# Dispatch of a mixture of experts: a root taken one tile later, row buffers filled ahead, the last shared experts at the end

## What was changed

The first transposes are put ahead of the wait for the output weights and bias. For batches 0 and 1, row buffer 3 is filled ahead of `normalise_x` of the batch after next, and `root_of_x` comes after the third tile's scatters and not the second's. For the last batch the shared experts' part on ScalarE comes after the fourth fill and not the second.

```diff
@@ tensor
+                turn_o(0)
                 pe.wait_ge(out_in, 32)
-                turn_o(0)
                 project(0)
@@ scalar
                 for b in range(B):
                     for q in range(NQ):
-                        fill(b, q)
+                        if q < 3 or b + 2 >= B:
+                            fill(b, q)
                         if q == 0 and b + 2 < B:
                             keep_oT(b + 2)
-                        if q == 1:
+                        if q == (1 if b < B - 1 else 3):
                             shared(b)
                             if b + 1 < B:
                                 exponential(b + 1)
                             if b + 2 < B:
                                 normalise_y(b + 2)
                         if q == 2 and b + 2 < B:
+                            fill(b, 3)
                             normalise_x(b + 2)
                             keep_hT(b + 2)
@@ gpsimd
                         scatter(b, q)
                         if q == 0 and b + 2 < B:
                             root_of_y(b + 2)
-                        if q == 1 and b + 2 < B:
+                        if q == 2 and b + 2 < B:
                             root_of_x(b + 2)
```

## The program it belongs to

```python
x = x + _layernorm(_L0_attn_ref(_layernorm(x), ...))
x = x + _layernorm(_L0_ffn_ref(_layernorm(x), Wr, br, W1, W2, Ws1, Ws2))
x = x + _layernorm(_L1_attn_ref(_layernorm(x), ...))
x = x + _layernorm(_L1_ffn_ref(_layernorm(x), ...))

def _L0_ffn_ref(hidden, Wr, br, W1, W2, Ws1, Ws2):
    s = sigmoid(xf @ Wr.T + br)                 # 32 scores a token
    # the best 4 of 8 groups by the sum of their two best, then the best 6 experts
    idx, w = ...                                # weights normalised, times 2.5
    routed = sum over chosen e of w_e * (square(relu(xf @ W1[e].T)) @ W2[e].T)
    shared = square(relu(hidden @ Ws1.T)) @ Ws2.T
    return shared + routed
```

## Baseline

| | |
|---|---|
| time, median of 3 runs | 2297.33 us (2293.14 to 2299.01) |
| the profiled execution's own time | 2294.93 us |
| its span, first to last instruction | 2293.2 us |
| mean granted TensorE clock | 0.875 of full speed |
| busy PE, DVE, ACT, POOL | 1778.8, 1446.0, 1098.5, 882.6 us |
| scatter, L1389 on POOL | 96 indirect DMAs, 100.9 us busy, 46.1 us idle before them |
| a scatter's issue, median; to its landing, median | 960 ns; 2.7 us |
| first load of the next stage, L1606 | at 504.45 us |

### One profiled run, no edit

The page is one execution under the profiler, slowest core; times in us unless marked ns, Lnnn a source line. Parts: engine busy times, 40 slices in busy tenths (PEclk is TensorE's granted clock), DMA queues, the critical chain, the costliest instruction groups (busy, mean ns, idle before and its releaser), DMA issues. The chain is left out here.

```text
span 2293.2 us, 38722 instructions
## 1 busy us (share of the span) xinstructions
PE 1778.8 (78%) x11186; PEld 1339.9 (58%) x11186; DVE 1446.0 (63%) x3103; ACT 1098.5 (48%) x2502; POOL 882.6 (38%) x980
## 2 busy tenths in 40 slices
PE   5799865329983268998588699999979849999970
PEld 2455443227772143333466567777769849999970
DVE  5567355714444758883778477777755358888855
ACT  1166533316662215884100067777755347777740
POOL 2134316737775610001255477777741410000015
PEclk9789767659997587998799899999999869999995
DMA  4423123456664354662244512232337154565523
GB/s 129 138 73 86 27 98 111 165 193 178 180 180 156 118 189 121 186 179 75 85 116 120 174 64 102 91 114 91 112 128 236 63 228 187 215 227 199 202 88 97
DMA packets 155388, 316.60 MB, mean 138 GB/s; under 512 B 22975, under 2 KB 83911, under 8 KB 149648
## 3 DMA queue, kind: packets, MB, share of 16 engines
q1 hardware_dynamic: 136064, 272.43, 35.9%
q0 software_dynamic: 15264, 34.00, 4.2%
q10 hardware_dynamic: 3968, 9.05, 1.3%
HBM read 200.69 MB, written 130.42 MB: 144 GB/s over the span
## 5 line engine op out<-in xcount | busy, mean ns | idle before, releaser
L565 POOL TENSOR_SCALAR d_att_probs<-d_att_probs,d_att_rinv 128x128 f32<-128x128 f32 (+3 forms) x256 | 276.4, 1085 | 115.8 <-DVE d_att_rinv L576 114.8
L463 PE MATMUL wide<-d_att_k,d_att_q 128*128 128x128 f32 (+3 forms) x512 | 182.3, 439 | 16.0 <-DMA d_att_k<-k_dram 16.0
L2461 PE MATMUL wide<-e_moe_hT_high,e_moe_w_high 128*128 128x256 f32 x644 | 183.1, 284 | 11.5 <-DVE e_moe_w_low L2531 11.5
L516 ACT ACTIVATE d_att_probs<-wide,d_att_nmax 128x128 f32<-128x128 f32 (+3 forms) x256 | 136.4, 533 | 112.3 <-DVE d_att_nmax L571 112.3
L1743 POOL DMA_INDIRECT y_rows<-b_moe_y,b_moe_dest x158 | 155.6, 985 | 73.6 <-issue 34.7
L2594 POOL DMA_INDIRECT e_out_got<-y_slots,e_pos x32 | 32.0, 1000 | 392.7 <-PEq L2588 383.5
L2461 PE MATMUL wide<-e_moe_hT_high,e_moe_w_low 128*128 128x256 f32 x644 | 183.0, 284 | 0.0
L2461 PE MATMUL wide<-e_moe_hT_low,e_moe_w_high 128*128 128x256 f32 x644 | 183.0, 284 | 0.0
L935 DVE TENSOR_REDUCE c_att_rmax<-wide 128x2 f32<-128x1024 f32 x128 | 152.6, 1221 | 22.7 <-PE wide L710 22.1
L2531 DVE TENSOR_TENSOR e_moe_w_low<-e_moe_w,e_moe_w_high 128x768 fp32r<-128x768 f32 x161 | 151.4, 955 | 19.3 <-ACT e_moe_w_high L2491 16.7
L849 ACT ACTIVATE c_att_probs<-bank 128x512 f32<-128x512 f32 x256 | 135.1, 597 | 43.3 <-PE bank L751 43.1
(11 more groups left out here) (413 smaller groups left out, 5400.9 us busy)
## 6 DMA issues: line engine op xcount, KB each, us to landing
e_moe_w<-in_e_w SPq DMA_DIRECT2D x23, 2688.0 KB, 9.7
b_moe_h<-h_rows SPq DMA_DIRECT2D x79, 264.0 KB, 2.9
h_slots<-c_att_zero SPq DMA_DIRECT2D x16, 1280.0 KB, 6.0
q_dram<-d_in_rot SPq DMA_DIRECT2D x64, 256.0 KB, 3.5
d_att_q<-q_dram SPq DMA_DIRECT2D x16, 1024.0 KB, 5.1
o_dram<-d_att_o SPq DMA_DIRECT2D x64, 256.0 KB, 2.0
d_out_oT<-o_dram SPq DMA_DIRECT2D x32, 512.0 KB, 5.7
b_out_got<-y_rows SPq DMA_DIRECT2D x16, 768.0 KB, 6.0
```

The lines of the kernel that those rows point to most:

```text
L463: nc.tensor.matmul(stile[qt], qs[s][:, u, qt * P:(qt + 1) * P], ks[s][:, 0, 0:w], start=True, stop=False)
L516: nc.scalar.activation(probs[j % 2][:, qt, 0:width[qt]], stile[qt], ACT.Exp, bias=nmax[:, j, qt:qt + 1], accum_out=rsum[:, j, qt:qt + 1]). ...
L565: g.tensor_scalar(tile, tile, rinv[:, j, qt:qt + 1], None, ALU.mult).then_inc(scaled, 1)
L2461: mm = nc.tensor.matmul(ph[f % 4][:, i * SLOTS:(i + 1) * SLOTS], up[x][:, k, i, f * P:(f + 1) * P], hT[s][y][:, k, :], start=(n == 0), sto ...
```

## On the chip

Run time stayed within half a per cent, down by 0.25%.

| | before | after |
|---|---|---|
| time, median of 8 runs each | 2296.99 us (2292.77 to 2299.01) | 2290.46 us (2286.32 to 2293.92) |
| the profiled execution's own time | 2294.93 us | 2293.10 us |
| its span | 2293.2 us | 2291.4 us |
| dispatch stage, its first DMA to the next stage's first load | 504.45 - 282.23 = 222.2 us | 502.54 - 281.53 = 221.0 us |

The ratio is 0.9975, with a 95% interval of 0.9964 to 0.9987: 5.7 us faster, between 3.0 and 8.3. The two profiled executions lie only 1.8 us apart; 1.2 us of that is in the stage and 0.7 us ahead of it.

What follows compares the result with a forecast made beforehand. The prediction took the dispatch stage as bound by GpSimd's scatters and a loop per batch, and ended by ScalarE's pads. Head -2 plus middle 5.6 made about +3.5 us, 2301 us, between 2295 and 2306.

Steps and rivals of the forecast that it cites:

- What ends the stage: Dispatch stage's end: ScalarE's sixteen pad writes, over at 495.34, end it, 3.6 us after the last scatter at 491.7.
- The end of the change: Dispatch stage's end: GpSimd's 5.19 us wait for the last rows is removed, but lies beside the end and gains nothing.
- The middle of the change: Batches 0 and 1: scatters filling GpSimd's idle time delay the next root by 2.8 us each, 5.6 us lost in all.
- The head: Dispatch stage's start: first transposes skip the bias wait, projection starts 2.6 us earlier; counted as 2 for a lower clock.
- The other side: Last batch's scatters set the stage's end; filled GpSimd waits and earlier head give some 12 us, 2285 us; over 0.3% faster: 0.08.
- the loop's 5.6: Loop per batch through root, router and shared expert: roots late by 2.8 us in each of two batches, 5.6 us in all.

Runs made afterwards that it cites:

- the kernel before with 24 and 8 pads: The kernel before the change, with 24 of the 32 pads on SyncE and 8 on ScalarE instead of 16 and 16: ratio 0.9991, 2292.93 us.
- the changed kernel with 24 and 8 pads: The changed kernel, with 24 of the 32 pads on SyncE and 8 on ScalarE: 2289.98 us, ratio 0.9978 to the kernel before the change.

## Looking back

### Why the prediction was wrong

The change was forecast as 3.5 us slower; it is 5.7 us faster (3.0 to 8.3). Taken step by step:

**What ends the stage.** The prediction held that ScalarE's pad writes end the stage, 3.6 us behind the last scatter, so that GpSimd's wait of 5.19 us for the last rows "lies beside the end". This is the step that failed. The prediction compared when the last pad (495.34 us) and the last scatter (491.7 us) had been issued, and not when SyncE and GpSimd could leave the stage. The pads had landed at 498.3; the last scatter landed at 495.4, but GpSimd then drained for 7.9 us, until 503.5, and only then did the next stage begin. The later of the two was GpSimd, by 5.2 us. On the scatter's landing the Trainium skill, "Perfetto Trace Analysis", section "DMA Instruction — SWDGE (GPSIMD)", says that such a DMA is reported as ended when its descriptors are made, not when its data has moved; the trace agrees, with 3.7 us between the end of the last scatter's row and GpSimd's branch.

**The end of the change.** Removing GpSimd's last wait was counted as nothing. With the last batch's shared experts moved behind the fills and nothing else changed, the kernel took 2286.71 us against 2294.58, a ratio of 0.9965: 8.0 us faster (5.0 to 11.0), with the stage 4.8 us shorter and GpSimd's drain starting 4.9 us sooner. That is the main cause of the gain. That the pads were no limit before is shown from the other side too: with a quarter of all pads moved from ScalarE to SyncE, so that they were over 12.8 us before the end, the kernel before took 0.9991 of its time (0.9979 to 1.0003), and the next stage still began right behind GpSimd's drain.

**The middle of the change.** With row buffer 3 filled ahead and the root taken a tile later, the forecast was a loss of 2.8 us in each of two batches, since the root now waits for six scatters whose rows come at 357, and TensorE takes its work in order. This was right: with this part alone the roots came 3.1 and 6.4 us late and the kernel was 4.4 us slower (2.1 to 6.7; 6.7 us in its stage). With only this part left out of the change, the ratio fell from 0.9975 to 0.9951. So filling GpSimd's idle time here costs about 5 us of what the other two parts give.

**The head.** For the first transposes put ahead of the wait two microseconds were forecast, with a slower projection behind a longer pause. With that alone the kernel was 3.0 us faster (1.1 to 5.0), 1.9 us of them in its stage; in the changed kernel's trace the projection began 2.7 us sooner and took 6.73 us against 5.39, more of it at a granted clock of 0.50, so that 1.4 us were left, where 2 were counted. The step holds. That the pause is what held the clock down was not tried.

**The other side.** The prediction's strongest way to a faster kernel was GpSimd setting the end, worth 12 us by filling all three of its waits (8.78 + 6.16 + 5.19 less 8 us; with the head's 2 us, which it names too, that adds up to 14). GpSimd did set the end, but only the last wait was worth anything, because the first two lie ahead of a root that the loop needs. And the pads, which had landed 5.2 us ahead of the end of GpSimd's drain, cap what an earlier drain can give.

**The sum, once more.** With both ways to the end in it, GpSimd's drain would end earlier by the head's 2 us and the 5.2 us wait and later by the loop's 5.6, and the pads, 3.5 us later at 498.3 + 3.5 = 501.8, would end the stage, 1.8 us earlier than 503.6. Measured from the stage's start, the pads of the changed kernel landed 3.8 us later than before (219.9 against 216.1) and did end the stage, which is 1.2 us shorter. So the pads did move nearly as forecast; what was wrong is the end that they were measured against.

The timed gain of 5.7 us is larger than these 1.2. By their times the three parts alone, end, middle and head, add up to -8.0 + 4.4 - 3.0 = -6.6 us, near the whole; by the stage's length in their single traces they add up to -4.8 + 6.7 - 1.9 = 0. What makes up the 4.5 us between 1.2 and 5.7 is left open. It was not seen in the stage: a second trace, of the changed kernel with a quarter of the pads moved, has a stage of 220.4 us, 0.6 us from the first. The attention stage ahead of it, which no kernel here changes, took from 184.2 to 189.7 us from barrier to barrier in the eight profiled executions, and less with a higher granted clock. Three of the four kernels with the early transposes had it near 184 us and three of the four without near 190; the other two, one of them the changed kernel, had 186.5 and 186.6. Eight traces do not show whether that is chance.

The stretch of the attention stage (stretch, its length, busy us of PE, PEld, DVE, ACT and POOL with counts, granted clock, DMA share, GB/s), before, where it took 189.7 us:

```profile
92.00:278.00 186.00, 180.32 (x1648) 100.10 (x1652) 111.11 (x158) 109.67 (x287) 64.84 (x179) 0.83 0.22 59
```

and in the changed kernel with the quarter of the pads moved, where it took 184.2 us and was over at 276.5:

```profile
92.00:278.00 186.00, 177.61 (x1667) 99.88 (x1668) 112.18 (x161) 109.92 (x288) 65.59 (x184) 0.86 0.22 59
```

### What to carry to other kernels

At a barrier, compare when each engine leaves, not when it issued its last work: add the landing and the drain behind it, which stand in the trace under the line of the block and not in the timeline of busy work. A change made of several parts is worth measuring in parts: here moving the last shared experts to the end gave 8 us, the early transposes 3 us, and the later root took about 5 us back. An idle gap ahead of an operation that a loop waits for is not free to fill with work that the loop does not need.

### What the runs showed of the hardware

- GpSimd's drain at the end of the stage with 96 scatters took 7.907 us in all eight traces, wherever it began. At the end of the next stage, after 158 scatters, it took 3.97 us in all of them, and after the last stage's 32 gathers 3.73 us in the trace of before. What sets these lengths was not tried.
- How long GpSimd waits for its scatters to land, from the end of the last one's row to its branch, differed with the pads around them. In the six traces with 16 and 16 pads it was 3.4 to 3.7 us, with pads still landing after the branch. In the kernel before with 24 and 8 pads, where all pads had landed 2.1 us before the last scatter was issued, it was 1.6 us; in the changed kernel with 24 and 8 pads, where they landed 1.1 us after the branch, 5.5 us. Why it is 5.5 there was not tried.
- In the attention stage ahead, which is the same in all eight kernels, the granted clock was 0.83 to 0.86 of full speed between 92 and 278 us, and the stage 184.2 to 189.7 us long. That is as much as the whole effect measured here.
